# Attention inner loop: row reciprocals turned as whole 128 x 128 tiles, and mask tiles made four at a time

## The chip, the cores and the metric

One Trainium2 chip, one of its cores. The metric is device time in microseconds (us) of one execution, the lower the better. Five engines work side by side and wait for each other through semaphores: TensorE (PE in the profile, its weight loads PEld), VectorE (DVE), ScalarE (ACT), GpSimd (POOL), and SyncE (SP), which here only issues DMAs.

## The reference, cut to what matters

A transformer block over x of 8 x 512 x 512: a layer norm without affine terms, cross-attention with 16 heads of 32 columns against a context, a residual, and a feed-forward part with a router. The change touches the attention only:

```python
scores = einsum('bhqd,bhkd->bhqk', q, k) / sqrt(32)
scores = where(mask == 0, -1e9, scores)
scores = scores + attn_bias            # (1, 16, 512, 512), one table for all batches
probs  = softmax(scores, axis=-1)
out    = einsum('bhqk,bhkd->bhqd', probs, v)
```

## The kernel before, in words

The kernel has three stages, one after the other: `project` (q, k, v and a mask tensor `pos`, left in DRAM), `attend`, and `blend` (output projection, router and feed-forward). The change lies in `attend`.

`attend` works on negated scores, so that the row maximum becomes a minimum. It makes 8 rounds (`ROUNDS`) of 16 steps (`QR`), 128 steps in all. A step, written (g, j), is one batch's 128 query rows (`qt`) for a group of four heads: four tiles of 128 x 512, number i = 0 to 3. The order of the work is written out by hand, engine by engine; each engine walks the same steps in its own function `step`, and the lags (`lagged`, `half_end`) say which older step a piece belongs to. Two consecutive steps make a half: the even step opens it, the odd step closes it.

- **GpSimd** (`step`, L699 to L710) makes the mask tile of each head, `pos - bias`, into `t_s` (L709), one instruction per tile. `t_s` has four step buffers (`NN`), so tile i of a step may be written only when TensorE has turned tile i of the step four earlier (semaphore `turned`, L708). In steps j = 1, 3, 5, 7, 9, 11 of each round (`DVE_NBM`) the last of the four tiles is left to VectorE. In the last four steps of every second round but the last, GpSimd also issues the load of the next head group's bias (L696).
- **TensorE** (`step`, L731 to L796) issues per step: four score matmuls (L742), which need all four row minima of the step before; the transposes of the previous step's tiles 0 and 1 (`turn`, 8 of 128 x 128, L753); in an odd step `spread` (L776); in an even step a quarter of the older half's weighted sums (`weigh`, L767); the transposes of tiles 2 and 3; then the remaining `weigh` matmuls, two quarters in an odd step, one in an even one.
- **VectorE** (`step`, L841 to L860): four `row_min` (L832), which add a score tile in PSUM to its mask tile and take the row minimum; in a `DVE_NBM` step the fourth is preceded by `take_bias` (L817), which subtracts the bias from the scores in PSUM, so that `pos` can serve as the mask tile; then two `keep` copies of turned tiles from PSUM (L839). In an even step there follow the reciprocal of the row sums of the half that has just ended (L852, 128 x 8 values) and the output `y` of an older half (L859). Then come the row minima of the odd step.
- **ScalarE** (`step`, L872 to L890): four exponentials with their row sums (L883), two `keep` copies (L870), and in an odd step the copy of the spread reciprocals to `r_rows` (L889).

`spread` brings the reciprocals, which lie one per query row and head, into the layout of the output, where a head's 32 columns are partitions and the query rows run along the free dimension. For each of the two steps of the half and each head it multiplies a column of `rinv`, broadcast to 32 columns, with the identity: 8 matmuls of 32 x 128, written into the first score tile's bank, `ps_s[:, 0]`. For that it waits until the step's own first row minimum is taken (L773). The trace counts 16 entries per `spread`, two passes for each.

Of the kernel before, what the change touches and what calls it, by code (L numbers as in the profile page):

```python
# [17 lines left out]
P = 128  # L18
# [3 lines left out]
ALU = mybir.AluOpType  # L22
# [5 lines left out]
B, S, D, H = 8, 512, 512, 16  # L28
# [499 lines left out]
def attend(nc, ident, bias, q_d, k_d, v_d, pos_d, att_d, x, wo_d, bo, rawU, rawV, kept, ahead):  # L528
# [9 lines left out]
    HALF = S // 2  # L538

    BANK = (0, 1, 0, 2)  # L540
    DVE_NBM = (1, 3, 5, 7, 9, 11)
    with ExitStack() as ctx:
        def sb(name, shape, dt=F32):
            return ctx.enter_context(nc.sbuf_tensor("a_" + name, shape, dt))

        def sem(name):
            return ctx.enter_context(nc.semaphore("a_" + name))
# [6 lines left out]
        nmax = sb("nmax", [P, NN, HG])  # L554
        pT = sb("pT", [P, 2, HG, NT, HALF])
        total = sb("total", [P, 2, 2, HG])
        rinv = sb("rinv", [P, 2, 2, HG])
        r_rows = sb("r_rows", [P, 2, HALF])
        y = sb("y", [P, 2, S])

# [8 lines left out]
        nbm_pool, nbm_dve = sem("nbm_pool"), sem("nbm_dve")  # L569
        scored, summed, exped, turned = sem("scored"), sem("summed"), sem("exped"), sem("turned")  # L570
        kept_act, kept_dve, weighed = sem("kept_act"), sem("kept_dve"), sem("weighed")
        inverted, rows_turned, rows_kept = sem("inverted"), sem("rows_turned"), sem("rows_kept")
        y_done = sem("y_done")
        y_out = [sem("y_out0"), sem("y_out1")]
        passed = sem("passed")
# [1 line left out]
        def pos_rows(j, qt, end):  # L577

            return ahead.pos[:, qt:end, :] if j == 0 else pos_more[:, j - 1, qt:end, :]
# [32 lines left out]
        def nbm_by_dve(j, i):  # L612
            return i == HG - 1 and j in DVE_NBM
# [7 lines left out]
        def tiles(at):  # L621

            return HG * (QR * at[0] + at[1])
# [68 lines left out]
        @block.gpsimd  # L692
        def _(pool):
            def load_bias(hg, qt):
                rows = slice(qt * P, (qt + 1) * P)
                pool.dma_start(bias_rows(0, HG, qt), bias[0, hg * HG:(hg + 1) * HG, rows, :].rearrange("h p n -> p h n")) \  # L696
                    .then_inc(bias_in[qt], 16)

            def step(hg, g, j, half):  # L699
                b, qt = j // GQ, j % GQ  # L700
                if qt == 0:
                    pool.wait_ge(pos_in[b], 16 * g + 16)
                if half == 0 and b == 0:
                    wait_bias(pool, hg, qt)
                for i in range(HG):
                    if nbm_by_dve(j, i):
                        continue
                    pool.wait_ge(turned, tiles((g, j)) + i + 1)  # L708
                    pool.tensor_tensor(out=t_s[:, j % NN, i:i + 1, :], in0=pos_rows(b, qt, qt + 1), in1=bias_rows(i, i + 1, qt),  # L709
                                       op=ALU.subtract).then_inc(nbm_pool, 1)  # L710

            halves = B // NG
            for hg in range(NC):
                for half in range(halves):
                    g = hg * halves + half
                    for j in range(QR):
                        step(hg, g, j, half)
                        if hg < NC - 1 and half == halves - 1 and j >= QR - GQ:
                            pool.wait_ge(nbm_pool, count(lambda j, i: not nbm_by_dve(j, i), (g, j), HG - 1))
                            load_bias(hg + 1, j % GQ)  # L720
            pool.wait_ge(kept.x_in, 16)
            pool.wait_ge(kept.bo_in, 16)
            for t in range(NT):
                pool.tensor_tensor(out=kept.x1[:, 0, t, :], in0=kept.x1[:, 0, t, :], in1=kept.bo_r[:, :], op=ALU.add) \
                    .then_inc(kept.xb_done, 1)

        @block.tensor
        def _(pe):
            pe.sem_inc(turned, NN * HG)

            def step(g, j, more):  # L731
                if more:
                    b, qt = j // GQ, j % GQ
                    if qt == 0:
                        pe.wait_ge(qk_in[b], 32 * g + 32)
                    if at := lagged(g, j, 1):
                        pe.wait_ge(summed, tiles(at) + HG)
                    if at := half_end(g, j, 3):
                        pe.wait_ge(rows_kept, half(at) + 1)
                    for i in range(HG):  # L740
                        rows = slice(i * DK, (i + 1) * DK)
                        pe.matmul(ps_s[:, i, :], q[rows, b, qt * P:(qt + 1) * P], k[rows, b, :],  # L742
                                  start=True, stop=True).then_inc(scored, 1)
                def turn(at, i):
                    if i == 0:
                        need(pe, kept_act, 2 * quad(at))
                    elif i == 2:
                        pe.wait_ge(kept_act, 2 * quad(at) + 1)
                    else:
                        need(pe, kept_dve, 2 * quad(at) - 2 + (i + 1) // 2)  # L750
                    pe.wait_ge(exped, tiles(at) + i + 1)
                    for kt in range(NT):
                        last = pe.transpose(ps_t[:, BANK[i], kt * P:(kt + 1) * P],  # L753
                                            t_s[:, at[1] % NN, i, kt * P:(kt + 1) * P], ident[:, :])
                    last.then_inc(turned, 1)

                def weigh(at, kt):
                    b, h = at[1] // GQ, at[1] % GQ // 2
                    if kt == 0:
                        if h == 0:  # L760
                            pe.wait_ge(v_in[b], 16 * at[0] + 16)
                        need(pe, y_done, half(at))
                        pe.wait_ge(kept_dve, 2 * quad(at) + 2)
                        pe.wait_ge(kept_act, 2 * quad(at) + 2)
                    for i in range(HG):
                        rows = slice(i * DK, (i + 1) * DK)
                        last = pe.matmul(ps_o[rows, :], v[:, b, kt, rows],  # L767
                                         pT[:, h, i, kt, :], start=kt == 0, stop=kt == NT - 1)
                    last.then_inc(weighed, 1)

                def spread(at):
                    pe.wait_ge(inverted, half(at) + 1)
                    pe.wait_ge(summed, tiles((g, j)) + 1 if more else TR * ROUNDS)  # L773
                    for n in range(2):
                        for i in range(HG):
                            last = pe.matmul(ps_s[i * DK:(i + 1) * DK, 0, n * P:(n + 1) * P],  # L776
                                             rinv[:, at[1] // 2 % 2, n, i:i + 1].broadcast_to([P, DK]),
                                             ident[:, :], start=True, stop=True)
                    last.then_inc(rows_turned, 1)

                at = lagged(g, j, 1)
                if at:
                    turn(at, 0)
                    turn(at, 1)
                if ended := half_end(g, j, 2):
                    spread(ended)
                if older := half_end(g, j, 3):
                    weigh(older, 2)
                if at:
                    turn(at, 2)  # L790
                    turn(at, 3)
                if ended:
                    weigh(ended, 0)
                    weigh(ended, 1)
                if older:
                    weigh(older, 3)  # L796

            walk(pe, step, 3)
# [13 lines left out]
        def _(dve):  # L812
# [28 lines left out]
            def step(g, j, more):  # L841
                if more:
                    for i in range(HG):
                        row_min(g, j, i)
                if at := lagged(g, j, 1):
                    keep(at, 1)
                    keep(at, 3)
                if at := half_end(g, j, 1):
                    p = at[1] // 2 % 2
                    dve.wait_ge(exped, tiles(at) + HG)  # L850
                    need(dve, rows_turned, half(at) - 1)
                    dve.reciprocal(rinv[:, p, :, :], total[:, p, :, :]).then_inc(inverted, 1)  # L852
                if at := half_end(g, j, 3):
                    p, h = at[1] // GQ % 2, at[1] % GQ // 2
                    dve.wait_ge(weighed, NT * (half(at) + 1))
                    dve.wait_ge(rows_kept, half(at) + 1)
                    if h == 0:
                        dve.wait_ge(y_out[p], 16 * (NG // 2 * at[0] + at[1] // GQ // 2) + 16)
                    dve.tensor_tensor(out=y[:, p, h * HALF:(h + 1) * HALF], in0=ps_o[:, :], in1=r_rows[:, at[1] // 2 % 2, :],  # L859
                                      op=ALU.mult).then_inc(y_done, 1)  # L860
# [738 lines left out]
```

## Time and profile before

| what | value |
|---|---|
| time, median of 3 runs | 1857.82 us (1855.59 to 1858.64) |
| the profiled execution: its own time, and its span | 1857.16 us, 1855.4 us |
| granted TensorE clock, mean over the span | 0.993 of full speed |
| PE, DVE, ACT, POOL busy over the whole span | 98%, 56%, 43%, 47% |
| attention stage, from its first scores to its last | 299.2 to 888.9 us of the span |
| the three stages, roughly | 300 us, 595 us, 960 us |

The profile lists what each engine ran and, for idle time, what released it. Starts are microseconds from the start of the span. Instructions on one engine overlap a little, so the spacing of starts is often shorter than a single duration; ends of matmuls are modelled, so a nearly always busy PE is not a PE at its peak. Spans on POOL are rough.

### The profile page before, as it was taken

The numbers are of one execution on the slowest core, as the hardware profiler recorded it, in microseconds if no ns is written. First come the engines' busy times: TensorE is split into PE (matmuls) and PEld (weight loads), VectorE is DVE, ScalarE is ACT, GpSimd is POOL, SyncE is SP. The second block draws the span as 40 slices with busy tenths as digits, with TensorE's granted clock in tenths as the row PEclk, the third lists the DMA queues.
The fourth block names the chain that finished last, engine by engine and source line by source line (L and its number), as shares of the span: only waits on it lengthen the run. The fifth ranks groups of instructions, "written<-read, shape, count | busy, mean of one in ns | idle before, by whom it ended". The sixth has DMA issues, their size and how long they took to land.

```text
span 1855.4 us, 31543 instructions
## 1 busy us (share of the span) xinstructions
PE 1810.7 (98%) x11680; PEld 1352.0 (73%) x11680; DVE 1044.7 (56%) x2432; ACT 797.3 (43%) x1750; POOL 876.4 (47%) x702
## 2 busy tenths in 40 slices
PE   8899998999999999999899999999999999999999
PEld 6788885555555555555687888888888888888887
DVE  6455555998998999899754423424234242333411
ACT  3222224888888888888431313113121131221310
POOL 1211216999999999999322222232222322223121
PEclk9999998999999999999999999999999999999999
DMA  8899899535335335431433553645546555355453
GB/s 304 308 315 327 314 337 331 190 120 201 113 117 198 122 120 175 142 114 47 159 110 127 181 181 127 212 161 171 182 130 205 172 170 184 124 197 178 147 189 129
DMA packets 198151, 340.10 MB, mean 183 GB/s; under 512 B 10608, under 2 KB 52208, under 8 KB 197488
## 3 DMA queue, kind: packets, MB, share of 16 engines
q1 hardware_dynamic: 194736, 325.50, 51.7%
q0 software_dynamic: 3264, 12.58, 1.9%
q8 instruction: 95, 1.56, 0.3%
q14 instruction: 56, 0.46, 0.1%
HBM read 268.84 MB, written 69.21 MB: 182 GB/s over the span
## 4 chain that ended last, share of the span: by engine, by line
PE 49%; DVE 1%; ACT 0%; issue 0%; DVEq 0%
PE n_ps_h L1496 18%; PE n_ps_y L1517 18%; PE n_ps_m L1420 9%; PE n_ps_y L1420 3%; PE n_ps_m L1414 1%; DVE k_x L1266 0%; DVE h_bias L1185 0%; DVE k_x L1121 0%; PE n_ps_y L1414 0%; PE n_ps_h L1472 0%; PE n_ps_h L1469 0%; DVE h_k L1194 0%; DVE n_stats L1124 0%; DVE h_q L1208 0%; ACT L1376 0%
## 5 line engine op out<-in xcount | busy, mean ns | idle before, releaser
L1093 POOL TENSOR_TENSOR n_g_l<-h_pos,n_g_h 128x512 fp32r<-128x512 f32 x128 | 175.5, 1371 | 609.4 <-DVE n_g_h L1274 609.4
L883 ACT ACTIVATE a_t_s<-a_t_s,a_nmax 128x512 f32<-128x512 f32 x512 | 365.2, 717 | 16.0 <-DVE a_nmax L832 15.9
L1496 PE MATMUL n_ps_h<-n_zT_h,n_w 128*128 128x512 f32 x1024 | 337.1, 390 | 0.0
L832 DVE CUSTOM_DVE_ANT_0 a_t_s<-a_ps_s,a_t_s 128x512 f32<-128x512 f32 x464 | 295.4, 688 | 45.4 <-PE a_ps_s L742 30.6
L753 PEld LDWEIGHTS a_ps_t<-ident,a_t_s 128*128 128x128 f32 x2048 | 220.5, 142 | 136.8 <-issue 108.8
L709 POOL TENSOR_TENSOR a_t_s<-a_pos,a_bias_t 128x512 f32<-128x512 f32 x256 | 318.1, 1284 | 0.2
L1517 PE MATMUL n_ps_y<-n_w,n_g_h 128*128 128x512 f32 x1024 | 316.6, 390 | 0.0
L1376 ACT ACTIVATE h_pos<-n_ps_h 128x512 f32<-128x512 f32 x128 | 75.7, 598 | 520.7 <-PE n_ps_h L1496 520.6
L753 PE MATMUL a_ps_t<-ident,a_t_s 128*128 128x128 f32 x2048 | 280.7, 280 | 0.3 <-ACT a_pT L870 0.3
L1274 DVE CAST n_g_h<-h_pos 128x512 fp32r<-128x512 f32 x128 | 54.6, 428 | 387.3 <-ACT h_pos L1376 387.3
L1496 PEld LDWEIGHTS n_ps_h<-n_zT_h,n_w 128*128 128x128 f32 x1024 | 192.7, 188 | 39.8
L1517 PEld LDWEIGHTS n_ps_y<-n_w,n_g_h 128*128 128x128 f32 x1024 | 191.2, 188 | 39.0
L1496 PE MATMUL n_ps_h<-n_zT_l,n_w 128*128 128x512 f32 x512 | 199.4, 390 | 0.0
L1517 PE MATMUL n_ps_y<-n_w,n_g_l 128*128 128x512 f32 x512 | 199.3, 389 | 0.0
L870 ACT ACTIVATE a_pT<-a_ps_t 128x512 f32<-128x512 f32 x256 | 151.7, 593 | 74.3 <-PE a_ps_t L753 74.2
L839 DVE COPY a_pT<-a_ps_t 128x512 f32<-128x512 f32 x256 | 164.4, 683 | 1.8 <-PE a_ps_t L753 1.8
L742 PE MATMUL a_ps_s<-h_k,h_q 32*128 32x512 f32 x1024 | 147.9, 647 | 17.0 <-DVE a_nmax L832 10.2
L767 PE MATMUL a_ps_o<-a_pT,a_v 128*32 128x256 f32 x2048 | 149.9, 388 | 0.0
L709 POOL TENSOR_TENSOR a_t_s<-a_pos,h_bias 128x512 f32<-128x512 f32 x96 | 119.9, 1284 | 0.0
L342 POOL TENSOR_TENSOR p_wf_l<-p_wf,p_wf_h 128x2048 fp32r<-128x2048 f32 x8 | 36.9, 4609 | 173.5 <-ACT p_wf_h L468 173.5
L1517 PEld LDWEIGHTS n_ps_y<-n_w,n_g_l 128*128 128x128 f32 x512 | 96.1, 188 | 20.1
L1496 PEld LDWEIGHTS n_ps_h<-n_zT_l,n_w 128*128 128x128 f32 x512 | 96.2, 188 | 19.7
(182 smaller groups left out, 2652.3 us busy)
## 6 DMA issues: line engine op xcount, KB each, us to landing
n_w<-wf_d SPq DMA_DIRECT2D x256, 512.0 KB, 4.2
a_pos<-pos_d SPq DMA_DIRECT2D x24, 1024.0 KB, 6.5
a_bias_t<-in_bias POOLq DMA_DIRECT2D x9, 1024.0 KB, 7.3
p_x_raw<-in_x SPq DMA_DIRECT2D x8, 1024.0 KB, 10.5
p_m_raw<-in_mask SPq DMA_DIRECT2D x8, 1024.0 KB, 13.5
k_d<-p_k_s SPq DMA_DIRECT2D x8, 1024.0 KB, 12.5
pos_d<-p_pos SPq DMA_DIRECT2D x8, 1024.0 KB, 12.1
v_d<-p_v_s SPq DMA_DIRECT2D x32, 256.0 KB, 5.4
```

The costliest lines, as they stand in the source:

```text
L709: pool.tensor_tensor(out=t_s[:, j % NN, i:i + 1, :], in0=pos_rows(b, qt, qt + 1), in1=bias_rows(i, i + 1, qt), op=ALU.subtract).then_inc(n ...
L742: pe.matmul(ps_s[:, i, :], q[rows, b, qt * P:(qt + 1) * P], k[rows, b, :], start=True, stop=True).then_inc(scored, 1)
L753: last = pe.transpose(ps_t[:, BANK[i], kt * P:(kt + 1) * P], t_s[:, at[1] % NN, i, kt * P:(kt + 1) * P], ident[:, :])
L767: last = pe.matmul(ps_o[rows, :], v[:, b, kt, rows], pT[:, h, i, kt, :], start=kt == 0, stop=kt == NT - 1)
L832: dve.tensor_tensor_reduce(t_s[:, j % NN, i:i + 1, :], ps_s[:, i:i + 1, :], added, 1.0, 3.0e38, ALU.add, ALU.min, nmax[:, j % NN, i:i + 1] ...
L839: dve.tensor_copy(dst, src).then_inc(kept_dve, 1)
L870: act.activation(dst, src, ACT.Copy).then_inc(kept_act, 1)
L883: act.activation(t_s[:, j % NN, i, :], t_s[:, j % NN, i, :], ACT.Exp, scale=-1.0, bias=nmax[:, j % NN, i:i + 1], accum_out=total[:, j // 2 ...
L1093: pool.tensor_tensor(out=g_l[:, f % NG, :], in0=g_f[:, f % NG, :], in1=g_h[:, f % NG, :].bitcast(F32), op=ALU.subtract).then_inc(g_low, 1)
L1420: last = pe.matmul(dst, stationary, moving, start=start and n == 0, stop=stop and n == len(passes) - 1)
L1496: last = pe.matmul(ps_h[:, f % 2, :], stationary, moving, start=i == 0, stop=i == len(passes) - 1)
L1517: last = pe.matmul(ps_y[:, t, :], gs[i], w2[:, f % NW, j, :], start=f == 0 and m == 0, stop=f == NF - 1 and m == 2)
```

## The change

Two things are changed, both in `attend`.

1. VectorE copies the reciprocals along 32 columns into a new tile `r_cols` (128 x 2 x 4 x 32 values per half) right after it has made them, with a wait for the reciprocal's own semaphore in between; a new semaphore `cols_spread` announces the copy. `spread` then makes two whole 128 x 128 transposes of `r_cols`, in place of the 8 broadcast matmuls.
2. GpSimd makes all of its mask tiles of a step in one instruction (four tiles, or three where VectorE makes the fourth), with `pos` broadcast over the heads, and waits for the last of the turned tiles once. The very first step still goes tile by tile. VectorE's share falls from 6 to 4 tiles of the 64 of a round: `DVE_NBM` is (1, 5, 7, 11).

```diff
-    DVE_NBM = (1, 3, 5, 7, 9, 11)
+    DVE_NBM = (1, 5, 7, 11)
...
-        rinv = sb("rinv", [P, 2, 2, HG])
+        rinv = sb("rinv", [P, 2, 2, HG, 1])
+        r_cols = sb("r_cols", [P, 2, 2, HG, DK])
...
-        inverted, rows_turned, rows_kept = sem("inverted"), sem("rows_turned"), sem("rows_kept")
+        inverted, cols_spread = sem("inverted"), sem("cols_spread")
+        rows_turned, rows_kept = sem("rows_turned"), sem("rows_kept")
...
-                for i in range(HG):
-                    if nbm_by_dve(j, i):
-                        continue
-                    pool.wait_ge(turned, tiles((g, j)) + i + 1)
-                    pool.tensor_tensor(out=t_s[:, j % NN, i:i + 1, :], in0=pos_rows(b, qt, qt + 1), in1=bias_rows(i, i + 1, qt),
-                                       op=ALU.subtract).then_inc(nbm_pool, 1)
+                n = HG - nbm_by_dve(j, HG - 1)
+                for first, end in ((0, n),) if g + j else ((i, i + 1) for i in range(n)):
+                    pool.wait_ge(turned, tiles((g, j)) + end)
+                    pool.tensor_tensor(out=t_s[:, j % NN, first:end, :],
+                                       in0=pos_rows(b, qt, qt + 1).broadcast_to([P, end - first, S]),
+                                       in1=bias_rows(first, end, qt), op=ALU.subtract).then_inc(nbm_pool, end - first)
...
                 def spread(at):
-                    pe.wait_ge(inverted, half(at) + 1)
+                    pe.wait_ge(cols_spread, half(at) + 1)
                     pe.wait_ge(summed, tiles((g, j)) + 1 if more else TR * ROUNDS)
                     for n in range(2):
-                        for i in range(HG):
-                            last = pe.matmul(ps_s[i * DK:(i + 1) * DK, 0, n * P:(n + 1) * P],
-                                             rinv[:, at[1] // 2 % 2, n, i:i + 1].broadcast_to([P, DK]),
-                                             ident[:, :], start=True, stop=True)
+                        last = pe.transpose(ps_s[:, 0, n * P:(n + 1) * P],
+                                            r_cols[:, at[1] // 2 % 2, n, :, :].rearrange("p h k -> p (h k)"), ident[:, :])
                     last.then_inc(rows_turned, 1)
...
                     dve.wait_ge(exped, tiles(at) + HG)
+                    dve.reciprocal(rinv[:, p, :, :, 0], total[:, p, :, :]).then_inc(inverted, 1)
+                    dve.wait_ge(inverted, half(at) + 1)
                     need(dve, rows_turned, half(at) - 1)
-                    dve.reciprocal(rinv[:, p, :, :], total[:, p, :, :]).then_inc(inverted, 1)
+                    dve.tensor_copy(r_cols[:, p, :, :, :], rinv[:, p, :, :, :].broadcast_to([P, 2, HG, DK])) \
+                        .then_inc(cols_spread, 1)
```

## Rows read from the trace of the kernel before

**Rows 1.** The page: busy time by engine, share of span, instructions.

```profile
PE 1810.7 (98%) x11680; PEld 1352.0 (73%) x11680; DVE 1044.7 (56%) x2432; ACT 797.3 (43%) x1750; POOL 876.4 (47%) x702
```

**Rows 2.** Busy time by stretch: length, PE, PEld, DVE, ACT, POOL, PE clock, DMA, GB/s.

```profile
600.00:650.00 50.00, 48.10 (x504) 27.29 (x504) 45.74 (x125) 43.22 (x113) 50.00 (x42) 1.00 0.40 135
```

**Rows 3.** Timeline of POOL: four single mask tiles, no wait between.

```profile
448.71 4.98 POOL L709 TENSOR_TENSOR a_t_s<-h_pos,h_bias 128x512 f32<-128x512 f32 x4
```

**Rows 4.** Timeline of PE: odd step without `take_bias`, then even and odd with.

```profile
592.47 1.14 PE L742 MATMUL a_ps_s<-h_k,h_q 32*128 32x512 f32 x8
...
597.26 1.14 PE L742 MATMUL a_ps_s<-h_k,h_q 32*128 32x512 f32 x8
...
607.88 1.14 PE L742 MATMUL a_ps_s<-h_k,h_q 32*128 32x512 f32 x8 [0.33 <-DVE a_nmax L832]
...
610.55 1.09 PE L753 MATMUL a_ps_t<-ident,a_t_s 128*128 128x128 f32 x8
...
612.14 1.14 PE L742 MATMUL a_ps_s<-h_k,h_q 32*128 32x512 f32 x8
...
614.33 0.64 PE L776 MATMUL a_ps_s<-ident,a_rinv 128*32 128x128 f32 x16
614.90 1.09 PE L753 MATMUL a_ps_t<-ident,a_t_s 128*128 128x128 f32 x8
...
617.11 1.14 PE L742 MATMUL a_ps_s<-h_k,h_q 32*128 32x512 f32 x8
```

**Rows 5.** Timeline of DVE around the same odd step.

```profile
611.67 1.28 DVE L839 COPY a_pT<-a_ps_t 128x512 f32<-128x512 f32 x2
612.87 0.19 DVE L852 RECIPROCAL a_rinv<-a_total 128x8 f32<-128x8 f32 x1
612.98 0.37 DVE L859 TENSOR_TENSOR a_y<-a_ps_o,a_r_rows 128x256 f32<-128x256 f32 x1
613.48 0.69 DVE L832 CUSTOM_DVE_ANT_0 a_t_s<-a_ps_s,a_t_s 128x512 f32<-128x512 f32 x1
...
615.32 0.69 DVE L817 TENSOR_TENSOR a_ps_s<-a_ps_s,a_bias_t 128x512 f32<-128x512 f32 x1
616.30 0.69 DVE L832 CUSTOM_DVE_ANT_0 a_t_s<-a_ps_s,h_pos 128x512 f32<-128x512 f32 x1 [0.29 <-DVE a_ps_s L817]
```

**Rows 6.** Timeline of PE: first scores, scores at a bias change, last scores.

```profile
299.23 2.09 PE L742 MATMUL a_ps_s<-h_k,h_q 32*128 32x512 f32 x8 [2.32 <-PEq L135]
...
454.61 1.14 PE L742 MATMUL a_ps_s<-h_k,h_q 32*128 32x512 f32 x8 [1.69 <-DVE a_nmax L832]
...
888.86 1.14 PE L742 MATMUL a_ps_s<-h_k,h_q 32*128 32x512 f32 x8
```

**Rows 7.** Groups by line, POOL: a subtraction of 2048 columns (`project`).

```profile
L342 POOL TENSOR_TENSOR p_wf_l<-p_wf,p_wf_h 128x2048 fp32r<-128x2048 f32 x8 | 36.9, 4609 | 173.5 <-ACT p_wf_h L468 173.5
```

**Rows 8.** DVE copies from SBUF to SBUF, by line: min/median/max ns, starts.

```profile
L1274 DVE CAST n_g_h<-h_pos x128: 414/427/473, 941.4 to 1844.7; 128x512 fp32r<-128x512 f32 x128
...
L1105 DVE CAST n_ru_h<-h_q x1: 676/676/676, 936.9 to 936.9; 128x1024 fp32r<-128x1024 f32 x1
L1105 DVE CAST n_vg_h<-h_bias x1: 1784/1784/1784, 942.1 to 942.1; 128x1024 fp32r<-128x1024 f32 x1
```

**Rows 9.** Timeline of POOL while the last of those ran (`blend`).

```profile
941.94 3.10 POOL L1093 TENSOR_TENSOR n_g_l<-h_pos,n_g_h 128x512 fp32r<-128x512 f32 x2 [10.99 <-DVE n_g_h L1274]
```

**Rows 10.** A DVE line with two SBUF inputs; its longest is the first.

```profile
L359 DVE TENSOR_TENSOR p_cT_l<-p_c_raw,p_cT_h x7: 2293/2293/4103, 36.8 to 253.1; 128x2048 fp32r<-128x2048 f32 x7
```

**Rows 11.** Timeline of POOL while that first one ran.

```profile
34.16 4.64 POOL L337 TENSOR_TENSOR p_wf_l<-p_wf,p_wf_h 128x2048 fp32r<-128x2048 f32 x1 [15.58 <-ACT p_wf_h L459]
```

**Rows 12.** Timeline of DVE: an instruction that waits for the one before it.

```profile
245.71 0.17 DVE L396 TENSOR_SCALAR p_q_fac<-p_pos_min 128x4 f32<-128x4 f32 x1
245.91 0.87 DVE L399 TENSOR_SCALAR p_fac_diag<-ident,p_q_fac 128x128 fp32r<-128x128 f32 x4
```

**Rows 13.** Busy time by stretch, columns as in rows 2: the stage's first scores.

```profile
300.00:302.50 2.50, 1.32 (x8) 0.00 (x0) 1.00 (x3) 0.27 (x1) 2.50 (x3) 0.50 1.00 273
```

## The prediction

> **What bounds the kernel now.** I read the page first, then the busy time by stretch, then the timelines of each engine over one pair of steps. The page's shares mislead: GpSimd is busy 47% of the whole span [rows 1], but within the attention stage it is busy 50.00 of 50 us [rows 2]. That is one of three limits that lie close together there. GpSimd makes four single tiles in 4.98 us without a pause [rows 3], 1.245 us a tile, so its 58 tiles of a round take 72.2 us. TensorE and VectorE form a loop of their own [rows 4, 5]: an even step lasts 612.14 - 607.88 = 4.26 us, an odd one 617.11 - 612.14 = 4.97 us with `take_bias` and 597.26 - 592.47 = 4.79 us without. A round of 8 even, 6 and 2 odd steps is 73.5 us, eight are 588. From the first scores to the end of the last step (888.86 + 4.79) the stage takes 594.4 us [rows 4, 6]; the other 6.6 us are its start and waits for GpSimd, such as the 1.69 us at a change of bias [rows 6]. So the stage runs at the TensorE-VectorE loop, with GpSimd 2% behind it. Note where that loop is tight: VectorE's `y` ends at 613.35 and the odd step's first `row_min` starts at 613.48, 1.34 us after the scores; `spread` follows that `row_min`, 0.85 us after its start [rows 4, 5].
>
> **The change, part by part.** All sums go against the profiled execution, 1857.2 us, which lies 0.7 below the median of 1857.82.
>
> *TensorE's `spread`.* Its matmuls now hold up the next turn by 614.90 - 614.33 = 0.57 us. Eight transposes take 1.09 us, so two cost about 0.27, 0.30 with the switch: 0.27 saved per pair [rows 4]. In an odd step without `take_bias` only 0.09 of that reaches the end: the second turn cannot start before ScalarE has freed its bank, which in the even step is 610.55 - 607.88 = 2.67 us after the scores, against 2.76 now [rows 4].
>
> *Two `take_bias` fewer per round.* Each costs VectorE 616.30 - 615.32 = 0.98 us [rows 5]; on the path it turns an odd step of 4.97 into one of 4.79.
>
> *GpSimd's batches.* Four tiles are 2048 columns. Bounds: 4.98 us if nothing is saved [rows 3], and below, the one row of that length, 4.61 us [rows 7]. I take 4.61, as it is the same subtraction in the same length; three tiles by interpolation 3.49. A round's tiles fall from 72.2 to 69.3 us, and the waits for GpSimd at bias changes go: 4 us of the 6.6. The page GPSIMD Engine Reference of the Trainium skill (section 3.1) gives 4497 ns for such an instruction; by it an estimate of the sum would be some 6 us lower than with the row's 4.61.
>
> *VectorE's wait and copy.* The reciprocal ends at 613.06; an instruction that waits for the one before it starts 0.03 us after its end [rows 12], so the copy is ready 0.95 us after the scores. Its upper bound for that gap is the 0.29 before `row_min` in [rows 5]; the lower is nearer, as it too follows a short result. The copy has 256 columns: copies from SBUF to SBUF of 1024 and 512 columns take 0.676 and 0.427 us [rows 8], hence 0.30, and at most the 0.37 of `y` [rows 5]. Behind it on VectorE are `y` and the four `row_min`, and behind the first of these `spread`, the second turn and the exponentials. Instructions overlap by 0.08 us (611.67 + 1.28 against 612.87, rows of the same group), so `row_min` follows the copy's start by 0.22 + 0.29 us. If the copy ran at once, it would start at 0.95 + 0.51 = 1.46 us after the scores instead of 1.34: 0.12 late.
>
> *But the copy cannot run at once, and this decides.* In [rows 8] the same kind of copy took 0.676 us alone and 1.784 us when it was issued at 942.1, with GpSimd at work since 941.94; the two GpSimd instructions there took 3.10 us [rows 9], also longer than 2 x 1.245. In [rows 10, 11] a VectorE instruction issued at 36.8 under a GpSimd one of 2048 columns ended at 40.9, 2.1 us after that one's end at 38.80, though it needs 2.29 in all: it was held until the GpSimd instruction was over. The SBUF — State Buffer page of the Trainium skill, section Who interferes with whom, has this as an exclusive lock on a shared port pair, kept for the whole instruction by whichever comes first; the trace agrees (38.80 and 40.9). Nothing that VectorE does in the attention stage today is a copy from SBUF to SBUF, so today's back-to-back GpSimd work costs it nothing. The new copy is one, in every pair, and the batches lengthen what it waits for from 1.245 to 4.61 us.
>
> How long it waits: once steps are longer than a batch, GpSimd is ahead and starts a batch when the tiles it waits for are turned, which in the even step is the end of the second turn, 610.55 + 1.09, plus 0.1: 0.40 us before the odd scores [rows 4]. It ends 4.21 us after them; a batch of three needs only the third tile, starts 0.55 earlier and ends at 2.54. The copy, ready at 0.95, waits 3.3 or 1.6 us, and `row_min` starts at 4.72 or 3.05. From there to the next scores: with `take_bias` 617.11 - 613.48 = 3.63; without, 0.85 to `spread` and 4.79 - 2.19 - 0.30 = 2.30 after it, 3.15 [rows 4, 5]. The batch begun in the even step before odd step j is for step j + 2. So j = 1, 7, 11 take 4.72 + 3.63 = 8.35 us each, j = 5 takes 6.68, j = 13 takes 7.87, and j = 3, 9, 15 take 6.20: 58.2 us, with the even steps 92.3 a round. Against 73.5 that is 18.8, times 8 rounds 150 us; less 4 for the waits that go.
>
> *TensorE's clock.* In the pairs with a batch of four TensorE would idle from 2.19 to 5.57 us after the scores, 3.4 us. At the stage's start, after 2.32 us of idling, the scores took 2.09 us instead of 1.14, at a granted clock of 0.50, its lower level of 1.2 GHz [rows 6, 13]. Bounds for 32 such pairs: nothing, or the 2.3 us behind `spread` twice as long, 74 us. I take 15, near the lower end, because in each pair matmuls run closely before and after the gap.
>
> Sum: 1857 + 150 - 4 + 15 = **2018 us**. Given the hold, 1970 (batches of 4.2, full clock) to 2085 (batches of 4.98, the clock low in most of the 32).
>
> **The rivals.**
>
> *A, faster: the copy is not held.* Its source is read with step 0 along 32 columns; every held or two-input instruction above read ordinary rows, and no row shows a broadcast copy beside a busy GpSimd. Then odd steps are 5.09 with and 4.70 without `take_bias`, a round 34.1 + 4 x 5.09 + 4 x 4.70 = 73.2, 2 us less over eight rounds; with the 4 of the waits: **1851 us**. It decides at a hold of about 0.2 us a pair: 32 pairs with `take_bias` then give the 6 us back. For it speaks only that the broadcast source is untested; against it, that the copy is otherwise of the kind that was held in [rows 8]. The Vector Engine (DVE) Microarchitecture Reference of the Trainium skill, section 5.1, says that a one-source operation reading one element 32 times did run in the mode that uses both ports; by it A falls and the sum stays 2018; no row here shows it.
>
> *B, a small loss: not held, but the gap is 0.29 and the copy 0.37 us.* `row_min` is then 0.45 late, odd steps are 5.42 and 4.94, a round 75.5: +16 - 4, 1869 us. Against it stands the gap of 0.03 [rows 12].
>
> *C, GpSimd becomes the bound:* batches save nothing and the copy isn't held. 60 tiles at 1.245 are 74.7 a round, 20 us more over eight: 1877 us. The row of 4.61 us [rows 7] speaks against it.
>
> **How the numbers follow.** The hold gets 0.68: three rows show it for VectorE instructions of this kind or with two inputs, one unseen property of the copy may exempt it. A gets 0.20 as forecast and 0.07 for landing within 0.2% (3.7 us, about what a measurement of this kernel can tell from no change); B 0.03 and C 0.02. Faster 0.20, same 0.07, slower 0.73. The range must reach from A to the hold, as both signs hold more than 2 in 10: 1849 to 2080; the likeliest case's own is 1970 to 2085.
>
> **What would show each step.** Right: in the groups by line, a VectorE copy into `r_cols`, 64 times, with a mean of 2 to 3 us instead of 0.30, ending just after a GpSimd instruction ends; GpSimd idle between batches of about 4.6 us, waiting for turned tiles; odd steps of 6 to 8 us and even ones of 4.26; TensorE idle before `spread`. Wrong: a copy of 0.30 us in the middle of a batch (then A), odd steps near 5, and a stage of about 588 us. `spread` should take about 0.3 us either way. A granted clock below 1.00 in the stage's slices would size the clock term.

## The result, and the profile after

The changed kernel takes **2039.74 us** (median of 4 runs, 2039.19 to 2042.04) against 1857.96 for the kernel before, measured beside it: a ratio of 1.0988, 95% interval 1.0971 to 1.1006. Its profiled execution took 2039.2 us, span 2037.4, against the 1857.2 and 1855.4 of before.

First the page: busy time by engine (answers to [rows 1]), and its line of the granted TensorE clock over 40 slices of the span.

```profile
PE 1837.8 (90%) x10784; PEld 1367.8 (67%) x10784; DVE 1199.4 (59%) x2480; ACT 803.6 (39%) x1750; POOL 848.3 (42%) x369
...
PEclk9999998989989899899989999999999999999999
```

VectorE is busy 155 us longer (1199.4 against 1044.7), while GpSimd is busy 28 us less. In the stretch of [rows 2] GpSimd has fallen from 50.00 of 50 us to 34.94, and the granted clock from 1.00 to 0.90:

```profile
600.00:650.00 50.00, 39.79 (x333) 22.05 (x331) 44.46 (x96) 32.98 (x85) 34.94 (x9) 0.90 0.29 92
```

Over the whole span TensorE is busy 27 us longer too (1837.8 against 1810.7, with fewer matmuls: part of them ran at the lower clock, below), ScalarE 6 us. In this stretch no engine is busier than before, VectorE included (44.46 against 45.74). So the stage does not work more, it waits. The groups by line say who waits, and with what VectorE is busy:

```profile
L710 POOL TENSOR_TENSOR a_t_s<-a_pos,a_bias_t 128x2048 f32<-128x2048 f32 (+1 forms) x72 | 300.4, 4177 | 92.2 <-PE a_ps_t L755 91.5
L854 DVE COPY a_r_cols<-a_rinv 128x256 f32<-128x256 f32 x64 | 170.3, 2661 | 2.2
L777 PE MATMUL a_ps_s<-ident,a_r_cols 128*128 128x128 f32 x128 | 29.5, 316 | 162.5 <-DVE a_nmax L832 161.9 <-DVE a_r_cols L854 0.7
```

The new copy of 256 columns takes 2.66 us on average, TensorE idles 162.5 us ahead of `spread`, and GpSimd idles between batches, waiting for turned tiles. One pair shows how the three hang together. The timelines of POOL, DVE and PE over an odd step with a batch of four (they answer to [rows 4, 5]):

```profile
634.16 4.52 POOL L710 TENSOR_TENSOR a_t_s<-a_pos,a_bias_t 128x2048 f32<-128x2048 f32 x1 [1.77 <-PE a_ps_t L755]
```

```profile
635.25 0.19 DVE L851 RECIPROCAL a_rinv<-a_total 128x8 f32<-128x8 f32 x1
635.48 3.35 DVE L854 COPY a_r_cols<-a_rinv 128x256 f32<-128x256 f32 x1
638.75 0.41 DVE L862 TENSOR_TENSOR a_y<-a_ps_o,a_r_rows 128x256 f32<-128x256 f32 x1
639.09 0.68 DVE L832 CUSTOM_DVE_ANT_0 a_t_s<-a_ps_s,a_t_s 128x512 f32<-128x512 f32 x1
```

```profile
634.51 1.14 PE L744 MATMUL a_ps_s<-h_k,h_q 32*128 32x512 f32 x8
635.58 1.10 PE L755 MATMUL a_ps_t<-ident,a_t_s 128*128 128x128 f32 x8
639.91 0.41 PE L777 MATMUL a_ps_s<-ident,a_r_cols 128*128 128x128 f32 x2 [3.24 <-DVE a_nmax L832]
640.16 1.04 PE L755 MATMUL a_ps_t<-ident,a_t_s 128*128 128x128 f32 x8
641.13 1.70 PE L769 MATMUL a_ps_o<-a_pT,a_v 128*32 128x256 f32 x16
642.76 2.09 PE L744 MATMUL a_ps_s<-h_k,h_q 32*128 32x512 f32 x8
644.78 1.10 PE L755 MATMUL a_ps_t<-ident,a_t_s 128*128 128x128 f32 x8
```

The copy is issued at 635.48, while the batch runs from 634.16 to 638.68, and ends at 638.83, 0.15 us after the batch. Of the 64 copies 62 take 1.8 to 4.5 us (the last two, behind GpSimd's last batch, 0.29), and each of these ends 0.14 to 0.16 us after the end of a GpSimd instruction. Behind the copy stand `y`, the row minimum (639.09), `spread` (639.91) and the second turn. TensorE idles 3.24 us, and then its `weigh` takes 1.70 us (1.07 at full clock) and the next scores 2.09 instead of 1.14. The busy time by stretch shows the clock there (columns as in [rows 2]; the seventh value is the granted clock):

```profile
634.60:635.60 1.00, 1.00 (x9) 0.24 (x9) 0.97 (x4) 1.00 (x3) 1.00 (x1) 1.00 0.00 0
...
642.80:644.80 2.00, 2.00 (x12) 0.50 (x9) 0.99 (x2) 0.68 (x2) 2.00 (x1) 0.50 0.54 48
644.90:646.00 1.10, 1.10 (x12) 0.90 (x16) 0.95 (x3) 0.52 (x2) 0.98 (x1) 1.00 0.99 380
```

From full speed ahead of the idle time it is at 0.50, the level of 1.2 GHz, for two microseconds, and back at 1.00 afterwards. The starts of the scores give the step lengths: even steps 4.26 as before; odd ones, from the second round on, 6.11 to 6.17 (j = 3, 9, 15), mostly 6.9 (j = 5), mostly 9.1 to 9.3 (j = 1, 7, 11, 13; where the slow scores fall into the even step, as above, that one has 5.2 and the odd one 8.2). From first to last scores the stage takes 773.2 us, against 589.6: 183.6 more, which is all of the loss of 182.

### The profile page after: what moved, and what is told of

Same layout as the page of the kernel before. It is cut to its first block and busy times, and to the rows that moved or that the text cites. A ratio compares the mean times of both kernels' runs of the same rounds, so it can differ in the third digit from the quotient of the medians.

```text
span 2037.4 us, 29529 instructions
## 1 busy us (share of the span) xinstructions
PE 1837.8 (90%) x10784; PEld 1367.8 (67%) x10784; DVE 1199.4 (59%) x2480; ACT 803.6 (39%) x1750; POOL 848.3 (42%) x369
## 5 line engine op out<-in xcount | busy, mean ns | idle before, releaser
L832 DVE CUSTOM_DVE_ANT_0 a_t_s<-a_ps_s,a_t_s 128x512 f32<-128x512 f32 x480 | 302.8, 683 | 76.5 <-PE a_ps_s L744 71.3
L710 POOL TENSOR_TENSOR a_t_s<-a_pos,a_bias_t 128x2048 f32<-128x2048 f32 (+1 forms) x72 | 300.4, 4177 | 92.2 <-PE a_ps_t L755 91.5
L755 PEld LDWEIGHTS a_ps_t<-ident,a_t_s 128*128 128x128 f32 x2048 | 244.3, 150 | 128.7 <-issue 101.4
L755 PE MATMUL a_ps_t<-ident,a_t_s 128*128 128x128 f32 x2048 | 301.5, 295 | 0.2 <-ACT a_pT L873 0.2
L777 PE MATMUL a_ps_s<-ident,a_r_cols 128*128 128x128 f32 x128 | 29.5, 316 | 162.5 <-DVE a_nmax L832 161.9
L769 PE MATMUL a_ps_o<-a_pT,a_v 128*32 128x256 f32 x2048 | 173.1, 441 | 0.0
L854 DVE COPY a_r_cols<-a_rinv 128x256 f32<-128x256 f32 x64 | 170.3, 2661 | 2.2
L744 PE MATMUL a_ps_s<-h_k,h_q 32*128 32x512 f32 x1024 | 153.6, 671 | 11.8 <-DVE a_nmax L832 9.0
L710 POOL TENSOR_TENSOR a_t_s<-a_pos,h_bias 128x2048 f32<-128x2048 f32 x24 | 109.4, 4558 | 66.5 <-PE a_ps_t L755 66.5
L777 PEld LDWEIGHTS a_ps_s<-ident,a_r_cols 128*128 128x128 f32 x128 | 13.7, 149 | 176.0 <-issue 170.6
## 6 DMA issues: line engine op xcount, KB each, us to landing
p_x_raw<-in_x SPq DMA_DIRECT2D x8, 1024.0 KB, 10.4
```

What stands on the lines that cost most here:

```text
L710: pool.tensor_tensor(out=t_s[:, j % NN, first:end, :], in0=pos_rows(b, qt, qt + 1).broadcast_to([P, end - first, S]), in1=bias_rows(first, ...
L755: last = pe.transpose(ps_t[:, BANK[i], kt * P:(kt + 1) * P], t_s[:, at[1] % NN, i, kt * P:(kt + 1) * P], ident[:, :])
L769: last = pe.matmul(ps_o[rows, :], v[:, b, kt, rows], pT[:, h, i, kt, :], start=kt == 0, stop=kt == NT - 1)
L832: dve.tensor_tensor_reduce(t_s[:, j % NN, i:i + 1, :], ps_s[:, i:i + 1, :], added, 1.0, 3.0e38, ALU.add, ALU.min, nmax[:, j % NN, i:i + 1] ...
L854: dve.tensor_copy(r_cols[:, p, :, :, :], rinv[:, p, :, :, :].broadcast_to([P, 2, HG, DK])) \
```

## The experiments

**1. The same spreading, with one operand in PSUM.** VectorE computes 0 x `ps_o` + `rinv` in place of the copy, so that one of its inputs is read from PSUM; only the very first half, where nothing stands in `ps_o` yet, keeps the copy. GpSimd's batches stay.

```diff
-                    dve.tensor_copy(r_cols[:, p, :, :, :], rinv[:, p, :, :, :].broadcast_to([P, 2, HG, DK])) \
-                        .then_inc(cols_spread, 1)
+                    older = half_end(g, j, 3)
+                    spread_in = rinv[:, p, :, :, :].broadcast_to([P, 2, HG, DK])
+                    if older:
+                        dve.wait_ge(weighed, NT * (half(older) + 1))
+                        dve.scalar_tensor_tensor(out=r_cols[:, p, :, :, :], scalar=0.0, op0=ALU.mult, op1=ALU.add, in1=spread_in,
+                                                 in0=ps_o[:, :].rearrange("p (n h k) -> p n h k", n=2, h=HG)) \
+                            .then_inc(cols_spread, 1)
+                    else:
+                        dve.tensor_copy(r_cols[:, p, :, :, :], spread_in).then_inc(cols_spread, 1)
```

> The changed kernel, but VectorE spreads the reciprocals with an instruction that reads one operand from PSUM (0 x ps_o + reciprocal) instead of a copy from SBUF to SBUF; first half of the stage's first pair excepted. Theory (the copy is held because it needs the port that GpSimd's running instruction has): this instruction is not held, takes 0.37 to 0.42 us like y, the first row_min of an odd step starts about 1.55 us after the scores, odd steps are 5.1 to 5.2 us with take_bias and 4.7 to 4.8 without, the time is 1849 to 1860 us. Rival (the loss is the wait for the reciprocal, the transposes or the batches): it stays above 2000 us.

Measured: 1861.06 us, ratio 1.0015 (1.0004 to 1.0026). The durations of what writes `r_cols` (min/median/max ns, first and last start), and a stretch of DVE and POOL:

```profile
L858 DVE SCALAR_TENSOR_TENSOR a_r_cols<-a_ps_o,a_rinv x63: 424/424/426, 332.2 to 901.3; 128x256 f32<-128x256 f32 x63
L862 DVE COPY a_r_cols<-a_rinv x1: 4686/4686/4686, 317.7 to 317.7; 128x256 f32<-128x256 f32 x1
```

```profile
617.50 0.19 DVE L851 RECIPROCAL a_rinv<-a_total 128x8 f32<-128x8 f32 x1
617.73 0.42 DVE L858 SCALAR_TENSOR_TENSOR a_r_cols<-a_ps_o,a_rinv 128x256 f32<-128x256 f32 x1
618.07 0.41 DVE L869 TENSOR_TENSOR a_y<-a_ps_o,a_r_rows 128x256 f32<-128x256 f32 x1
618.40 0.68 DVE L832 CUSTOM_DVE_ANT_0 a_t_s<-a_ps_s,a_t_s 128x512 f32<-128x512 f32 x1
```

```profile
317.71 4.52 POOL L710 TENSOR_TENSOR a_t_s<-a_pos,h_bias 128x2048 f32<-128x2048 f32 x1
...
614.57 4.56 POOL L710 TENSOR_TENSOR a_t_s<-a_pos,h_bias 128x2048 f32<-128x2048 f32 x1
619.10 3.46 POOL L710 TENSOR_TENSOR a_t_s<-a_pos,a_bias_t 128x1536 f32<-128x1536 f32 x1
```

In the middle of a batch the spreading takes 0.42 us, 63 times with 2 ns between shortest and longest, and with that 2039.7 - 1861.1 = 178.7 us of the change's time are gone. The one copy that is left took 4.69 us, to 0.15 us after the end of the batch at 317.71, and its odd step 10.2 instead of about 4.7: those 5.5 us put the result 1 us above what was expected. The Trainium skill's page SBUF — State Buffer, section Who interferes with whom, says that a VectorE instruction with at most one SBUF input and outside the two-port modes doesn't contend with GpSimd; the trace agrees (424 ns under a batch, against 4686 for the copy).

This instruction differs from the copy in its operation too, not in the place of an operand alone. But the changed kernel itself has copies that read PSUM, the `keep` copies of turned tiles:

```profile
L839 DVE COPY a_pT<-a_ps_t x256: 672/682/692, 312.5 to 1080.3; 128x512 f32<-128x512 f32 x128
```

All 256 lie within 20 ns of each other: the 203 that ran wholly under a GpSimd instruction take 672 to 692 ns, the 10 that met none 678 to 692. So being a copy isn't enough to be held.

**2. The batches alone.** GpSimd's batches and four `take_bias` a round as in the change, `spread` by 8 broadcast matmuls as before.

```diff
 # against the kernel before
-    DVE_NBM = (1, 3, 5, 7, 9, 11)
+    DVE_NBM = (1, 5, 7, 11)
...
-                for i in range(HG):
+                for first, end in ((0, n),) if g + j else ((i, i + 1) for i in range(n)):
```

> The kernel before with GpSimd's batches and the shorter DVE_NBM list, with the old spread by broadcast matmuls and no copy on VectorE. Theory: nothing on VectorE is held, GpSimd falls to about 94% of the stage or less, the waits at changes of bias go, two odd steps a round go from 4.97 to 4.79: 1848 to 1854 us. Rival (the batches themselves cost, because row_min waits for all tiles of a step or because a batch saves nothing): 1870 us or more.

Measured: 1852.2 us, ratio 0.9970 (0.9958 to 0.9981). From the second round on a round takes 72.95 us where it took 73.3 to 75.4, the waits at changes of bias are gone, and GpSimd still has no pause worth naming:

```profile
600.00:650.00 50.00, 49.65 (x531) 28.57 (x529) 45.65 (x126) 44.24 (x117) 49.60 (x12) 1.00 0.34 110
```

So the batches by themselves harm nobody: they are a small gain.

**3. The copy alone.** Copy and whole transposes as in the change, GpSimd tile by tile and six `take_bias` as before.

```diff
 # against the changed kernel
-    DVE_NBM = (1, 5, 7, 11)
+    DVE_NBM = (1, 3, 5, 7, 9, 11)
...
-                for first, end in ((0, n),) if g + j else ((i, i + 1) for i in range(n)):
+                for i in range(HG):
```

> The changed kernel with GpSimd's tiles one by one again and the old DVE_NBM list; copy and transposes stay. Theory: the copy waits for the end of a single tile only, at most 1.24 us and 0.6 in the mean, so it lasts 0.3 to 1.5 us, mean about 0.9; odd steps are about 5.6 and 5.2 us, the time 1875 to 1905 us. Rival (the copy costs the same whatever GpSimd runs): above 2000 us.

Measured: 1901.42 us, ratio 1.0235 (1.0221 to 1.0249). The copies (first row) have a median of 0.54 us; one of the long ones beside the POOL row it ran under:

```profile
L854 DVE COPY a_r_cols<-a_rinv x64: 293/537/3701, 316.7 to 944.0; 128x256 f32<-128x256 f32 x64
```

```profile
609.87 2.26 DVE L854 COPY a_r_cols<-a_rinv 128x256 f32<-128x256 f32 x1
```

```profile
607.01 4.96 POOL L711 TENSOR_TENSOR a_t_s<-a_pos,a_bias_t 128x512 f32<-128x512 f32 x4
```

The copy is held with single tiles too; the batches make it worse, since they lengthen what it waits for. But note the long one: it ends at 612.13, 0.16 us after the *last* of the four tiles (611.97), although the tile during which it was issued ended about a tile (1.24 us) earlier. A hold can thus outlast the instruction that causes it, when GpSimd has the next one ready. That was not expected: the longest copy here takes 3.70 us, where at most 1.5 had been put down.

**4. Reciprocals made wide at once.** One reciprocal of the sums, broadcast to 256 columns, replaces reciprocal, wait and copy.

```diff
 # against the changed kernel
-                    dve.reciprocal(rinv[:, p, :, :, 0], total[:, p, :, :]).then_inc(inverted, 1)
-                    dve.wait_ge(inverted, half(at) + 1)
...
-                    dve.tensor_copy(r_cols[:, p, :, :, :], rinv[:, p, :, :, :].broadcast_to([P, 2, HG, DK])) \
-                        .then_inc(cols_spread, 1)
+                    dve.reciprocal(r_cols[:, p, :, :, :], total[:, p, :, :, :].broadcast_to([P, 2, HG, DK])) \
+                        .then_inc(inverted, 1)
```

> The changed kernel with the reciprocal written straight into r_cols from a broadcast source: one VectorE instruction of 256 columns from SBUF to SBUF, no copy and no wait for the reciprocal. If only copies and their kin take the second port: not held, 0.35 to 0.5 us, 1847 to 1858 us. If every instruction from SBUF to SBUF of that size is held: mean 2 to 3 us, 2010 to 2040 us.

Measured: 1923.55 us, ratio 1.0349 (1.0335 to 1.0363), which neither of the two had:

```profile
L851 DVE RECIPROCAL a_r_cols<-a_total x64: 1740/1743/1746, 318.3 to 961.3; 128x256 f32<-128x256 f32 x64
```

It isn't held, since its 64 durations lie within 6 ns whatever GpSimd does. But it is slow by its own: 1.743 us for 256 columns against 0.192 for 8, so (1743 - 192) / 248 = 6.25 ns a column. The odd row minima start 1.3 us later than in the kernel before, and odd steps take 5.7 to 6.3 us. So an SBUF source and an SBUF destination alone don't make an instruction wait for GpSimd either.

**5. TensorE kept at work in the gap.** 24 transposes of the identity stand between the first turn and `spread` of j = 1, 7, 11, 13, into a bank that is free then and written again later; the output is untouched.

```diff
 # against the changed kernel, the second part in TensorE's step
+    FILL = 24
...
+                    if more and j in (1, 7, 11, 13):
+                        need(pe, kept_dve, 2 * quad(at))
+                        for _ in range(FILL):
+                            pe.transpose(ps_t[:, BANK[3], 0:P], ident[:, :], ident[:, :])
                     spread(ended)
```

> In j = 1, 7, 11, 13 TensorE gets 24 transposes of the identity between its first turn and spread (about 3.3 us at full clock), written into a bank that is free at the time and written again later, so the output doesn't change. Theory (what the forecast undersized is the clock: scores and weigh run at half speed behind the idle time): the copy is held as long as before, scores behind the gap take 1.14 us again and weigh 1.07, the odd steps of those pairs fall from 9.2 to about 8.4 us, the round from 96 to 100 to about 93, in all 25 to 35 us less than the changed kernel: 2005 to 2015. Rival (the steps are longer for another cause, so the half-speed matmuls are only seen beside it, or TensorE has slack there): 2035 or more, steps still above 9.

Measured: 2011.57 us, ratio 1.0826 (1.0811 to 1.0841), 28 us less than the change. A pair on PE, its copy on DVE, and the granted clock behind the gap:

```profile
620.84 1.09 PE L756 MATMUL a_ps_t<-ident,a_t_s 128*128 128x128 f32 x8
621.77 2.78 PE L790 MATMUL a_ps_t<-ident 128*128 128x128 f32 x24
625.20 0.41 PE L778 MATMUL a_ps_s<-ident,a_r_cols 128*128 128x128 f32 x2 [0.65 <-DVE a_nmax L837]
625.45 1.04 PE L756 MATMUL a_ps_t<-ident,a_t_s 128*128 128x128 f32 x8
626.41 1.07 PE L770 MATMUL a_ps_o<-a_pT,a_v 128*32 128x256 f32 x16
627.98 1.14 PE L745 MATMUL a_ps_s<-h_k,h_q 32*128 32x512 f32 x8 [0.49 <-issue]
```

```profile
620.72 3.40 DVE L859 COPY a_r_cols<-a_rinv 128x256 f32<-128x256 f32 x1
```

```profile
625.20:627.90 2.70, 2.28 (x26) 1.46 (x26) 2.41 (x8) 2.70 (x8) 1.27 (x1) 1.00 0.00 0
```

The copy is held as long as in the change (3.40 us), and yet `weigh` and the scores are back at 1.07 and 1.14 us, and the odd step is 8.2 instead of 9.2. More matmuls made the kernel faster: the clock is a loss of its own. The 28 us are what this filling gave back, net of what it moves elsewhere, and not the clock's whole price: seven stretches at 0.50 are left in the stage behind its start, and the mean over the span is 0.988, against 0.965 in the change and 0.993 in the kernel before.

**6. GpSimd lets the copy go first.** All instructions are those of the change; GpSimd only waits for the copy ahead of its odd batch.

```diff
 # against the changed kernel, in GpSimd's step
+                if j % 2 and (at := lagged(g, j, 4)):
+                    pool.wait_ge(cols_spread, QR // 2 * at[0] + at[1] // 2 + 1)
```

> GpSimd waits, before its batch for an odd step, for the copy that was made in the even step three before it; all instructions are those of the changed kernel. Theory (the copy costs what it waits for GpSimd and nothing else): the copy runs at about 0.3 us in nearly all pairs, odd steps 4.7 to 5.1 us; GpSimd needs 9.12 us for two batches of four between copies, which is about the pair's length, so a short hold may stay in half of the pairs: 1852 to 1872. Rival (the copy is slow by its own, as a broadcast read, or the batches of 2048 columns hurt TensorE or VectorE otherwise): 1950 or more.

Measured: 1874.09 us, ratio 1.0092 (1.0076 to 1.0108), 2 us above the range expected and 166 us below the change. The copies; then one that was held, and one that waited for nothing; and in the same order the batch that held the first, and the batch that waited for the second:

```profile
L856 DVE COPY a_r_cols<-a_rinv x64: 293/295/3948, 318.3 to 914.1; 128x256 f32<-128x256 f32 x64
```

```profile
605.71 2.76 DVE L856 COPY a_r_cols<-a_rinv 128x256 f32<-128x256 f32 x1
618.31 0.29 DVE L856 COPY a_r_cols<-a_rinv 128x256 f32<-128x256 f32 x1
```

```profile
603.78 4.53 POOL L712 TENSOR_TENSOR a_t_s<-h_pos,h_bias 128x2048 f32<-128x2048 f32 x1
...
618.84 4.56 POOL L712 TENSOR_TENSOR a_t_s<-h_pos,a_bias_t 128x2048 f32<-128x2048 f32 x1 [2.15 <-DVE a_r_cols L856]
```

Undisturbed rounds take 73.4 us. Twelve copies still take over half a microsecond. The one at 605.71 ran under an *even* batch, which this wait doesn't order, after bias loads had made GpSimd late; the rounds with such loads take 76.6 to 77.9. Add the first held copy (3.95 us) in the first round, and the 16 us over the kernel before are accounted for in kind, though not split to the microsecond.

**7 and 8. Versions that might win.** With the batches, GpSimd has room for two more tiles: experiment 2 with `DVE_NBM = (5, 11)`. And experiment 1 with the same two tiles, its one copy replaced by the wide reciprocal, so that nothing is held.

```diff
 # against experiments 2 and 1
-    DVE_NBM = (1, 5, 7, 11)
+    DVE_NBM = (5, 11)
...
-                        dve.tensor_copy(r_cols[:, p, :, :, :], spread_in).then_inc(cols_spread, 1)
+                        dve.reciprocal(r_cols[:, p, :, :, :], total[:, p, :, :, :].broadcast_to([P, 2, HG, DK])).then_inc(cols_spread, 1)
```

(The second hunk belongs to the latter alone.)

> The batches alone (spread as before), and VectorE makes only 2 of 64 tiles (j = 5, 11). GpSimd then needs 14 batches of 4.56 and 2 of 3.46 = 70.8 us a round, under the loop's 72.9. Each tile that VectorE no longer makes takes 0.18 us off an odd step: 2 x 0.18 x 8 = 2.9 us less than the batches with four such tiles, 1849 to 1851. Rival (at 97% GpSimd becomes the bound in places): 1853 to 1860.

> The spreading instruction that reads one operand in PSUM, as in the first run, with the one copy that was left there replaced by a wide reciprocal (1.74 us, not held), and two tiles of 64 by VectorE. Theory (spreading by 0.42 us delays the odd row minima by about 0.29 us, and spares 0.3 us of spread, which mostly had cover): 5 us less than the first run for the one held copy, 2 to 3 for the tiles: 1852 to 1855, above the batches alone with two tiles by 2 to 5 us. Rival (two whole transposes are worth more than the copy costs once nothing is held): at or below the batches alone with two tiles.

Measured: 1848.68 us, ratio 0.9948 (0.9935 to 0.9961), and 1849.65, ratio 0.9957 (0.9944 to 0.9970). The first is 0.3 us below what was expected, the second 2 us below. Both beat both kernels, by half a percent the one before; between them the difference is within the intervals. In the first GpSimd is again busy 50.00 of 50 us and the round takes 72.6 to 73.0; in the second nothing is held (63 spreads, one reciprocal):

```profile
L858 DVE SCALAR_TENSOR_TENSOR a_r_cols<-a_ps_o,a_rinv x63: 423/424/426, 330.2 to 891.5; 128x256 f32<-128x256 f32 x63
L862 DVE RECIPROCAL a_r_cols<-a_total x1: 1753/1753/1753, 320.3 to 320.3; 128x256 f32<-128x256 f32 x1
```

The second also shows what the whole transposes are worth once they are free of the hold: odd steps without `take_bias` take 4.68 instead of 4.78, those with it 5.2 instead of 4.9 to 5.0. With six and two a round, that is nothing: 6 x 0.10 gained, 2 x 0.28 lost. The rival of this run came near: it isn't dearer by the 2 to 5 us that I had put on it.

## Why the prediction was right, and where its sizes were off

**The likeliest case, the hold, is what happened.** 62 copies are held to within 0.16 us after the end of a GpSimd instruction; the same spreading with an operand in PSUM isn't held, a copy with its source in PSUM (`keep`) isn't, and the same copy ahead of the batch isn't either (runs 1 and 6). The property that might have exempted it, the source read with step 0 along 32 columns, doesn't. By the page Vector Engine (DVE) Microarchitecture Reference of the Trainium skill, section 5.1, a one-source operation that reads one element 32 times still ran in the mode that uses both ports; the trace fits that, with 293 ns alone and up to 4.5 us under a batch, but shows the hold and not the ports. That the result lies in the stated range of 1849 to 2080 says little, since this reached from one sign to the other; it also lies in the hold's own 1970 to 2085.

Step by step, forecast against measured:

| step | forecast | measured |
|---|---|---|
| copy ready, after the odd scores | 0.95 us | 0.97 (635.48 - 634.51) |
| batch of four | 4.61 us | 4.51 to 4.58 |
| its start before and end after the odd scores | 0.40, 4.21 us | 0.35, 4.17 |
| `row_min` after the scores | 4.72 us | 4.58 |
| odd steps j = 1, 7, 11 / 13 / 5 / 3, 9, 15 at full clock (run 5, where undisturbed) | 8.35 / 7.87 / 6.68 / 6.20 | 8.2 / 7.65 / 6.9 / 6.1 |
| a round at full clock | 92.3 us | 92.2 (run 5's shortest), 93.7 in two others without bias loads |
| TensorE's clock | +15 us | +28 given back by run 5 (2039.7 - 2011.6) |
| bias changes | -4 us (the old waits go) | -4 borne out by run 2; about +7 of a new kind, for which nothing was put |
| total, profiled execution | 2018 us | 2039.2 |

One round of run 5 comes within 0.1 us of the forecast. That is in part luck: the four-tile steps came out shorter and the step j = 5 longer, and in that round j = 11 took 8.56 and j = 15 6.41 us. Two terms were mis-sized. **The clock**: "15, near the lower end, because in each pair matmuls run closely before and after the gap" was the wrong reason. Full activity on both sides didn't keep the clock up: after 3.2 us of idling `weigh` and the scores, or the turn and `weigh`, ran at half speed in nearly all four-tile pairs. The changed kernel's pair at 508 us, and its clock:

```profile
507.91 0.41 PE L777 MATMUL a_ps_s<-ident,a_r_cols 128*128 128x128 f32 x2 [3.27 <-DVE a_nmax L832]
508.16 1.76 PE L755 MATMUL a_ps_t<-ident,a_t_s 128*128 128x128 f32 x8
509.85 1.94 PE L769 MATMUL a_ps_o<-a_pT,a_v 128*32 128x256 f32 x16
```

```profile
508.00:510.00 2.00, 2.00 (x14) 1.67 (x18) 1.71 (x6) 2.00 (x7) 0.00 (x0) 0.57 0.00 0
```

Slack softened it, by these rows and not by a run of its own: turn and `weigh` take 1.76 and 1.94 us instead of 1.04 and 1.07, some 1.6 us more, but in run 5's pair the scores waited 0.49 us, and the step grew only from 8.2 to 9.2.

**The bias changes**: I let the 4 us of waits go and put nothing in their place. They do go (run 2's stage is 6.3 us shorter from first to last scores, of which the fewer `take_bias` give 2.9), but with the hold GpSimd's lateness comes back by another way: a bias load delays a batch, the batch's end moves, and the copy waits with it. In this step the scores began at 463.80, and the batch behind the load 0.82 us after them instead of 0.35 ahead:

```profile
463.67 0.92 POOL L698 DMA_DIRECT2D h_bias<-in_bias  x1 [0.32 <-POOL a_t_s L710]
464.62 4.51 POOL L710 TENSOR_TENSOR a_t_s<-a_pos,a_bias_t 128x2048 f32<-128x2048 f32 x1
```

```profile
464.75 4.54 DVE L854 COPY a_r_cols<-a_rinv 128x256 f32<-128x256 f32 x1
```

The copy waits for nearly the whole batch, and the step takes 10.4 us. The three rounds that load bias take 98.8, 98.3 and 98.1 us where their neighbours take 95.9 to 96.3: 2.3 each, 7 in all. With 2018 + 13 + 7 = 2038 the sum stands within 2 us of the profiled execution, some of it by errors that cancel. The interval for the hold had a slip too: batches of 4.2 us at full clock give 2018 - 22 - 15 = 1981, not 1970.

**The rivals.** A (not held, 1851) falls, but its steps come out nearly as worked out: where the copy runs freely in run 6, odd steps take 5.07 to 5.12 with `take_bias` and 4.55 to 4.60 without, forecast 5.09 and 4.70. B's gap of 0.29 us didn't come: reciprocal and copy start 0.23 us apart, with the reciprocal 0.19 long. C falls with the batch's 4.5 us; its price was wrong as well, since 74.7 us a round is 1.2 more than the loop's 73.5, which over eight gives 1867 and not 1877. The two parts of the change do opposite things: batches alone give 0.3%, the copy alone costs 2.35%, and together they cost 9.9%, since the one lengthens the instruction for which the other waits.

## What to carry to other kernels

Before adding a small VectorE instruction to a stage in which GpSimd is always busy, look at what it is and where its operands lie: here a copy from SBUF to SBUF waited for GpSimd's instruction, the same spreading with an operand in PSUM cost its own 0.42 us, and a reciprocal from SBUF to SBUF waited for nothing but was slow. Longer GpSimd instructions saved time (4.52 us for four tiles instead of 4.98) and lengthened every such wait; ordering them behind the small copy by one semaphore gave 166 of the 182 us back. And an idle gap of 3.2 us on TensorE was dearer here than 3.2 us, because what followed ran at 1.2 GHz for at least two microseconds.

## What the runs showed that I had not expected

- A reciprocal from SBUF to SBUF isn't held by GpSimd, but costs 6.25 ns a column: 1.743 us for 256 (run 4).
- A hold can last over more than one queued GpSimd instruction: 2.26 us with single tiles of 1.24 us, at most 3.70 (run 3). In all, 13 of the 62 copies that were held saw more than one tile end. Behind 42 of the 62 GpSimd paused by itself; but 20 ended after a tile though the next followed at once, such as the one at 520.79 (0.50 us). What decides between the two wasn't tried.
- Idle work on TensorE, 2.78 us of transposes nobody reads, made the kernel 28 us faster than the change alone (run 5).
